# A two-layer graph kernel: head and tail reordered, filler matmuls, and the last weights and last sum moved to VectorE

**Profile.** How to read it: one execution, slowest core, us unless ns; L and a number is a source line. 1 busy time by engine, 2 the same in 40 slices (tenths; PEclk the granted TensorE clock), 3 DMA queues, 4 the chain that set the end, 5 groups by cost and what they waited for, 6 DMA issues and landing times.

```text
span 2467.0 us, 93157 instructions
## 1 busy us (share of the span) xinstructions
PE 2436.7 (99%) x33472; PEld 2391.4 (97%) x33472; DVE 2363.9 (96%) x8910; ACT 2323.6 (94%) x5761; POOL 789.7 (32%) x2058
## 2 busy tenths in 40 slices
PE   7999999999999999999999999999999999999997
PEld 6999999999999999999999999999999999999997
DVE  7999999999999999999999999999999999999996
ACT  7999999999999999999999999999999999999996
POOL 2233333332333333323333333233333332333332
PEclk9999999999999999999999999999999999999999
DMA  0000000000000000000000000000000000000000
GB/s 24 6 9 4 9 9 4 9 7 6 9 4 9 9 4 9 8 5 9 4 9 9 4 9 8 5 9 4 9 9 4 9 8 5 9 4 9 9 1 5
DMA packets 38467, 17.64 MB, mean 7 GB/s; under 512 B 4528, under 2 KB 38448, under 8 KB 38448
## 3 DMA queue, kind: packets, MB, share of 16 engines
q1 hardware_dynamic: 37584, 17.06, 2.4%
q10 hardware_dynamic: 864, 0.33, 0.1%
HBM read 13.18 MB, written 4.19 MB: 7 GB/s over the span
## 4 chain that ended last, share of the span: by engine, by line
PE 98%; ACT 1%; issue 0%; DVE 0%; POOL 0%; DMA 0%; SPq 0%; POOLq 0%; DVEq 0%
PE ring L670 74%; PE contr L686 20%; PE contr L695 1%; PE misc L715 1%; PE misc L716 1%; PE misc L707 1%; PE misc L703 1%; ACT a L568 0%; ACT h L559 0%; PE misc L711 0%; DMA betar<-in_beta 0%; SPq L233 0%; DVE h L397 0%; DVE st L405 0%; POOL l0rs L269 0%
## 5 line engine op out<-in xcount | busy, mean ns | idle before, releaser
L670 PE MATMUL ring<-w2m,h 128*128 128x128 f32 x16384 | 1897.8, 276 | 2.4 <-DVE h L397 2.4
L670 PEld LDWEIGHTS ring<-w2m,h 128*128 128x128 f32 x16384 | 1862.5, 192 | 16.0 <-issue 15.8
L405 DVE BATCH_NORM_STATS2 st<-a 128x6 f32<-128x256 f32 x4096 | 1436.1, 410 | 75.2 <-ACT a L568 63.6
L559 ACT ACTIVATE h<-uv 128x128 f32<-128x128 f32 x4096 | 1313.2, 411 | 0.1
L568 ACT ACTIVATE a<-ring 128x1024 f32<-128x1024 f32 x1024 | 1141.4, 1115 | 111.1 <-PE ring L670 111.1
L397 DVE TENSOR_SCALAR h<-uv 128x128 f32<-128x128 f32 x4096 | 953.6, 289 | 2.7 <-ACT uv L576 2.7
L686 PE MATMUL contr<-a,z 128*32 128x128 f32 x16384 | 501.7, 278 | 6.7 <-POOL z L305 6.7
L686 PEld LDWEIGHTS contr<-a,z 128*32 128x32 f32 x16384 | 465.1, 108 | 23.1 <-POOL z L305 6.9
L289 POOL TENSOR_TENSOR nw<-y,var 128x64 f32<-128x64 f32 x128 | 46.0, 360 | 824.1 <-ACT y L594 824.1
L278 POOL TENSOR_SCALAR sq<-st,b2len,sums 128x64 f32<-128x64 f32 x128 | 92.2, 721 | 244.7 <-DVE st L405 244.7
L328 POOL TENSOR_SCALAR eprs<-epmv 128x1 f32<-128x1 f32 x64 | 18.8, 294 | 246.4 <-DVE epmv L451 246.4
(11 more groups left out here) (63 smaller groups left out, 847.8 us busy)
## 6 DMA issues: line engine op xcount, KB each, us to landing
nodes<-in_x SPq DMA_DIRECT2D x64, 64.0 KB, 1.7
adjn<-in_adj SPq DMA_DIRECT2D x64, 64.0 KB, 1.9
adjt<-in_adj_t SPq DMA_DIRECT2D x64, 64.0 KB, 1.8
out<-adjn SPq DMA_DIRECT2D x64, 64.0 KB, 1.6
ident<-in_ident ACTq DMA_DIRECT2D x1, 64.0 KB, 2.1
w0t<-in_w_t ACTq DMA_DIRECT2D x1, 64.0 KB, 2.3
b0r<-in_b ACTq DMA_DIRECT2D x1, 64.0 KB, 2.9
w2raw<-in_w SPq DMA_DIRECT2D x1, 64.0 KB, 2.8
```

Of the source, the lines that this page charges most:

```text
L405: last = ve.bn_stats(st[:, n0:n0 + 2, :].rearrange("p e c -> p (e c)"), a[:, g, 2 * b * HID:2 * b * HID + 2 * HID])
L559: last = ac.activation(h[:, p % HRING, half * UNITS + e, :], uv[:, late, 1, :], ACT.Relu, bias=uv[:, late, 0, i:i + 1])
L670: last = pe.matmul(ring[:, 2 * TURN[p] + half, HID * e:HID * (e + 1)], h[:, p % HRING, half * UNITS + e, :], w2m[:, :], start=True, stop=True)
```

**Timings so far.**

| | before |
|---|---|
| median of 3 runs | 2469.62 us |
| profiled execution: time, span | 2469.01 us, 2467.0 us |
| PE, PEld, DVE, ACT, POOL busy | 2436.7, 2391.4, 2363.9, 2323.6, 789.7 us |
| share of the chain that ended last | PE 98%, ACT 1%, all others under 1% |
| products (L670): 16384 matmul instructions | 1897.8 us busy |
| contraction (L686): 16384 matmul instructions, 128 in each half graph | 501.7 us busy |
| first product of the first graph starts | at 18.52 us |
| last product of the last graph ends | at about 2447.5 us |
| granted TensorE clock, 2447.5 to 2454.2 us | 0.80 |
| granted TensorE clock, 2454.2 to 2458.0 us | 0.50 |
| granted TensorE clock, 18.4 to 30 us | 1.00 |

**Reference program.**

```python
def gnn0(X, A, W, b):                      # A: 64 x 128 x 128
    A_hat = A + eye(N)
    d = (sum(A_hat, -1) + 1e-6) ** -0.5
    support = einsum('bnm,bmf->bnf', d[:, :, None] * A_hat * d[:, None, :], X)
    return relu(einsum('bnf,of->bno', support, W) + b)

def gnn1(x, adj, W1, b1, W2, b2, gamma, beta):
    hi, hj = x @ W1[:H], x @ W1[H:]
    h = relu(hi[:, :, None, :] + hj[:, None, :, :] + b1)
    y = layernorm(h @ W2 + b2) * gamma + beta      # one row for each pair (i, j)
    return einsum('bij,bijh->bih', adj, y)

x = layernorm(x + gnn0(x, adj, W0, b0))
x = layernorm(x + gnn1(x, adj, W1, b1, W2, b2, gamma, beta))
```

**Change tried.** In the head, GpSimd works out the degrees ahead of its wait for the constants, VectorE runs the first graph's first-layer chain ahead of its work on `w2` and `b2` (with `make_x1` in the middle of that work), GpSimd makes the first LayerNorm's factor ahead of that of `b2`, ScalarE's table load comes after its DMA issues, `adjn` is loaded ahead of `nodes`, and the clearing of `st` is gone. TensorE gets filler matmuls (`warm`) whose result nobody reads: 6 after `linear`, 5 after `project`, 18 after the last product. In the tail, the second half's weights, the last sum and the last scaling go from GpSimd to VectorE. In every graph GpSimd now adds the beta term to `x1` early (`side`), which leaves one sum for after `ep_gamma` in place of two. The diff, with context lines cut:

```diff
         ep_gamma = sem("ep_gamma")
-        ep_x1 = sem("ep_x1")
+        ep_side = sem("ep_side")
         ep_sum = sem("ep_sum")
...
         N_CONST_L0 = 6 * 16
-        N_FILLED = 4
+        N_FILLED = 3
...
                 b0_ = b - 1
+                sy.dma_start(adjn[:, ds(at, 1), :], adj[ds(b0_, 1), :, :].rearrange("b n f -> n b f")).then_inc(loaded, 16)
                 sy.dma_start(nodes[:, ds(at, 1), :], x[ds(b0_, 1), :, :].rearrange("b n f -> n b f")).then_inc(loaded, 16)
-                sy.dma_start(adjn[:, ds(at, 1), :], adj[ds(b0_, 1), :, :].rearrange("b n f -> n b f")).then_inc(loaded, 16)
                 sy.dma_start(adjt[:, ds(at, 1), :], adj_t[ds(b0_, 1), :, :].rearrange("b n f -> n b f")).then_inc(loaded, 16)
...
-            def scale_beta(s, at):
+            def side(s, at):
+                after_earlier(gp, ep_done, s - 1)
                 gp.tensor_tensor(ep[:, 0, :], betar[:, :], rsum[:, ds(at, 1)].broadcast_to([N, HID]), ALU.mult).then_inc(ep_beta, 1)
-            def combine(s, at):
+                gp.wait_ge(ep_beta, s)
+                gp.wait_ge(x1_kept, s)
+                gp.tensor_tensor(ep[:, 2:3, :], ep[:, 0:1, :], nodes[:, ds(at, 1), :], ALU.add).then_inc(ep_side, 1)
+            def combine(s):
                 gp.wait_ge(ep_gamma, s)
-                gp.wait_ge(x1_kept, s)
-                gp.tensor_tensor(ep[:, 2:3, :], ep[:, 1:2, :], nodes[:, ds(at, 1), :], ALU.add).then_inc(ep_x1, 1)
-                gp.wait_ge(ep_x1, s)
-                gp.wait_ge(ep_beta, s)
-                gp.tensor_tensor(ep[:, 3, :], ep[:, 2, :], ep[:, 0, :], ALU.add).then_inc(ep_sum, 1)
-            def finish(s, at):
+                gp.wait_ge(ep_side, s)
+                gp.tensor_tensor(ep[:, 3, :], ep[:, 2, :], ep[:, 1, :], ALU.add).then_inc(ep_sum, 1)
+            def final_rstd(s):
                 wait_apart(gp, ep_aggr, s)
...
                 gp.tensor_tensor(eprs[:, 1:2], eprs[:, 0:1], neghalf[:, :], ALU.pow).then_inc(ep_rstd, 1)
-                gp.tensor_tensor(ep[:, 2, :], ep[:, 3, :], epmv[:, 0:1].broadcast_to([N, HID]), ALU.subtract).then_inc(ep_centred, 1)
+            def finish(s, at):
+                final_rstd(s)
+                gp.tensor_tensor(ep[:, 0, :], ep[:, 3, :], epmv[:, 0:1].broadcast_to([N, HID]), ALU.subtract).then_inc(ep_centred, 1)
                 gp.wait_ge(ep_rstd, s)
                 gp.wait_ge(ep_centred, s)
-                gp.tensor_tensor(adjn[:, ds(at, 1), :], ep[:, 2:3, :], eprs[:, 1:2].unsqueeze(1).broadcast_to([N, 1, HID]), ALU.mult).then_inc(ep_done, 1)
+                gp.tensor_tensor(adjn[:, ds(at, 1), :], ep[:, 0:1, :], eprs[:, 1:2].unsqueeze(1).broadcast_to([N, 1, HID]), ALU.mult).then_inc(ep_done, 1)
...
                     variance(s - 1, 1)
-                    scale_beta(s - 1, back)
+                    side(s - 1, back)
                     newton(s - 1, 1)
...
                 if not first:
-                    combine(s - 1, back)
+                    combine(s - 1)
                     finish(s - 1, back)
+            degree(1, 1)
             gp.wait_ge(consts_l0, N_CONST_L0)
-            degree(1, 1)
             scale_x(1, 1)
+            layer0_rstd(1)
             gp.wait_ge(b2s, 3)
...
             gp.tensor_tensor(b2len[:, 1:2], b2len[:, 0:1], neghalf[:, :], ALU.pow).then_inc(b2len_ready, 1)
-            layer0_rstd(1)
             keep_x1(1, 1)
...
             end = BATCH % SLOTS
-            raw_variance(BATCH, 1)
-            variance(BATCH, 1)
-            scale_beta(BATCH, end)
-            newton(BATCH, 1)
-            weights(BATCH, 1, end)
-            weights_by_node(BATCH, 1)
-            combine(BATCH, end)
-            finish(BATCH, end)
+            side(BATCH, end)
+            final_rstd(BATCH)
...
-            ve.memset(st[:, :, :], 0.0).then_inc(filled, 1)
+            row_sums(1, 1)
             ve.wait_ge(filled, N_FILLED)
-            row_sums(1, 1)
+            ve.wait_ge(consts_l0, N_CONST_L0)
+            scale_linear(1)
+            residual(1, 1)
+            layer0_stats(1)
+            layer0_aggr(1)
             ve.wait_ge(consts, N_CONST)
...
             ve.tensor_scalar(sums[:, 3:4], sums[:, 2:3], HID * EPS, None, ALU.add).then_inc(w2s, 1)
+            make_x1(1)
             ve.wait_ge(b2len_ready, 2)
...
-            ve.wait_ge(consts_l0, N_CONST_L0)
-            scale_linear(1)
-            residual(1, 1)
-            layer0_stats(1)
-            layer0_aggr(1)
-            make_x1(1)
             ve.wait_ge(uv_early, 1)
...
                 take_stats(PAIRS - 1, part)
+            k, n0 = half_no(BATCH, 1), HALFN
+            end = BATCH % SLOTS
+            ve.wait_ge(wn_ready, k - 1)
+            ve.wait_ge(a_stat, BATCH * PAIRS)
+            ve.tensor_scalar(sq[:, :], st[:, n0:n0 + HALFN, 1], b2len[:, 2:3], sums[:, 3:4], ALU.mult, ALU.add).then_inc(sq_ready, 1)
+            ve.wait_ge(sq_ready, k)
+            ve.tensor_tensor(var_raw[:, :], sq[:, :], st[:, n0:n0 + HALFN, 2], ALU.add).then_inc(raw_ready, 1)
+            ve.wait_ge(raw_ready, k)
+            ve.tensor_scalar(var[:, :], var_raw[:, :], 1.0 / HID, EPS, ALU.mult, ALU.max).then_inc(var_ready, 1)
+            ve.wait_ge(y0_ready, k)
+            ve.tensor_tensor(nw[:, 0, :], y0[:, :], var[:, :], ALU.mult).then_inc(nw_q, 1)
+            C = HALF // COLG
+            adj_v = adjt[:, ds(end, 1), :].rearrange("p o (q r) -> p (o q) r", q=COLG)[:, :, C * UNITS:2 * C * UNITS]
+            ve.tensor_tensor(nw[:, 3, :].rearrange("p (c q e) -> p q c e", q=COLG, e=UNITS), adj_v.rearrange("p q (c e) -> p q c e", e=UNITS),
+                             y0[:, :].rearrange("p (c q e) -> p q c e", q=COLG, e=UNITS), ALU.mult).then_inc(nw_w, 1)
+            ve.wait_ge(nw_q, k)
+            ve.tensor_tensor(nw[:, 1, :], nw[:, 0, :], y0[:, :], ALU.mult).then_inc(nw_r, 1)
+            ve.wait_ge(nw_r, k)
+            ve.tensor_scalar(nw[:, 2, :], nw[:, 1, :], -0.5, 1.5, ALU.mult, ALU.add).then_inc(nw_c, 1)
+            ve.wait_ge(nw_w, k)
+            ve.wait_ge(nw_c, k)
+            z_v = z[:, ZW * HALFN:2 * ZW * HALFN].rearrange("p (u r) -> p u r", r=ZW)[:, :, ZP:ZW]
+            ve.tensor_tensor(z_v, nw[:, 3, :].unsqueeze(2), nw[:, 2, :].unsqueeze(2), ALU.mult).then_inc(w_ready, 1)
+            ve.tensor_tensor(wn[:, :, C:2 * C, :], nw[:, 3, :].rearrange("p (c q e) -> p q c e", q=COLG, e=UNITS),
+                             nw[:, 2, :].rearrange("p (c q e) -> p q c e", q=COLG, e=UNITS), ALU.mult).then_inc(wn_ready, 1)
             sum_row(BATCH)
...
             scale_gamma(BATCH)
+            ve.wait_ge(ep_gamma, BATCH)
+            ve.wait_ge(ep_side, BATCH)
+            ve.tensor_tensor(ep[:, 3, :], ep[:, 2, :], ep[:, 1, :], ALU.add).then_inc(ep_sum, 1)
             end_stats(BATCH)
             end_aggr(BATCH)
+            ve.wait_ge(ep_rstd, BATCH)
+            ve.tensor_scalar(adjn[:, end, :], ep[:, 3, :], epmv[:, 0:1], eprs[:, 1:2], ALU.subtract, ALU.mult).then_inc(ep_done, 1)
...
-            ac.preload_act_table_set("natural_log_exp_and_others")
             for dst, src in ((ident[:, :], ident_in), (w0t[:, :], w0_t),
...
                 ac.dma_start(dst, src).then_inc(consts_l0, 16)
+            ac.preload_act_table_set("natural_log_exp_and_others")
             ac.wait_ge(consts_l0, N_CONST_L0)
...
         def _(pe):
+            def warm(count, turn):
+                for n in range(count):
+                    pe.matmul(ring[:, 2 * turn, 0:128], ident[:, :], ident[:, :], start=True, stop=True)
             def products(s, p, base):
...
             linear(1)
+            warm(6, 0)
             transpose_x1(1)
             project(1)
+            warm(5, 0)
             pe.wait_ge(w2s, 6)
...
             iteration(BATCH, False, True)
+            pe.wait_ge(a_moved, BATCH * PAIRS - 3)
+            warm(18, TURN[PAIRS - 4])
             contract_half(BATCH, 1)
```

**Effect.** The kernel needs nearly the same time, 0.21% less.

The kernel takes 2464.23 us (median of 14 runs, 2462.6 to 2465.37), beside 2469.0 us for the kernel before, also 14 runs. The ratio is 0.9979 with a 95% interval of 0.9972 to 0.9986: 5 us, or 0.21%, faster. The profiled execution took 2464.31 us with a span of 2462.4 us.

The account below looks back on a forecast made before the run. TensorE was taken to bound the kernel from first product to last (98% of the chain of waits). Tail 4.5 us plus head 1.8 us made 6.3 us, 2469.6 to 2463.3 us, range 2460.8 to 2466.3.

Parts of the forecast that it names:

- the head: Start of the kernel, up to 18.5 us: degree, first-layer chain and fillers together give 1.8 us.
- the tail: End of the kernel, after 2447.5 us: weights, clock, one sum and one fused scaling together give 4.5 us.
- Weights on VectorE: Tail: the last weights' steps leaving GpSimd take 0.2 to 0.25 us each against 0.4 to 0.5: minus 1.5 us.
- Full clock for the last contraction: Tail: 18 fillers keep the clock at full, so the last contraction's 5.76 us falls to 3.9: minus 1.8 us.
- One sum and one fused scaling on VectorE: Tail: one sum replaces two on GpSimd, minus 0.7 us; one scaling replaces the last subtraction and multiplication, minus 0.5 us.
- the chain to `x1`: Head: it no longer queues behind the w2 work, though x1 queues behind part of it; about 0.9 us in all.
- its part from the degree: Head: the degree's two steps move under the constants' load: minus 0.8 us.
- Fillers in the head: Head: fillers quicken the first products, at most about 1.1 us, counted as 0.9 us.
- ScalarE hides most of the first product's cold start: Head: ScalarE is nearly full, idle only 0.75 us before its second move, limiting the fillers to about 1.1 us.
- The middle: Between head and tail: only GpSimd's sums move, GpSimd is busy 32% of the span, and nothing shortens the TensorE-bound stretch.
- the way to a slower kernel: Woven stretch: reordered GpSimd work or fillers delay a wait 0.1 us a graph, ending near 2470.5 to 2475 us; slower 0.04.

**Why the prediction held, and where it was off.**

The forecast was 2463.3 us, range 2460.8 to 2466.3, with 4.5 us from the tail and 1.8 us from the head. The kernel takes 2464.23 us. Of the 6.3 us forecast 4.8 came: the tail as forecast, the head hardly at all. The range held because it had room for losing most of the head.

**The main cause of the gain: the tail, 4.6 us.** From ScalarE's move of the last product to the end the profile has 14.8 us in place of 19.4, and the kernel with the old head and the new tail (and the early beta sum) had the same 14.8 us and ran at 0.9982 of before, beside 0.9979 for the whole change. Term by term:

- Weights on VectorE, forecast 1.5 us: measured 1.46. The size came out better than its working. I had counted eight steps in all, at 0.4 to 0.5 us on GpSimd. The rows have eight on GpSimd beside ScalarE's two, of 0.24 to 0.44 us each, 2.72 us together; on VectorE the same eight are 0.20 to 0.32 us, 1.91 us together. The other 0.65 us is mostly shorter gaps between the steps.
- Full clock for the last contraction, forecast 1.8 us: the contraction went from 5.69 to 3.85 us. With the fillers taken out of the changed kernel it took 5.24 us in place of 3.91, so the fillers as such are worth 1.3 us. The other 0.5 us does not follow the length of the wait: the kernel before took 5.76 us after 6.73 us of idling, and the kernel before with only the early beta sum 5.08 us after 6.93. It is likely how long the clock stayed down in one execution or another, and each of these is a single profile. The granted clock was 0.50 (1.2 GHz) at its start without fillers and 1.00 (2.4 GHz) with them. The Trainium skill's TensorE: Matmul & The Clock Gate (Part 1: The HAM clock gate) says that the throttled state is the default and activity releases it, and that the point of the transition varies from run to run; the rows agree with both, with full clock behind the fillers and 5.08 to 5.76 us for the same contraction without them.
- One sum and one fused scaling on VectorE, forecast 0.7 and 0.5 us: measured 0.74 and 0.54.

**The step that failed: the head, forecast 1.8 us.** At the first contraction 0.7 us of it stands, at the start of the last product's move nothing. I followed the chain to `x1` (forecast 0.9 us earlier, measured 13.62 to 12.71; of its part from the degree, forecast 0.8 us, 0.68 came) and took it that the rest would follow. I did not ask what GpSimd would be running beside the `w2` work once that was moved behind `x1`. GpSimd clears `z` right after it keeps `x1`, for 3.54 us, and two VectorE `tensor_scalar` rows of the work on `w2` and `b2` (`b2dir` and `b2len`), 0.29 and 0.21 us before, took 3.76 and 3.56 us and ended with it. The centred weights `w2m`, which every product needs, came at 17.96 us in place of 11.34, and the first product started 0.3 us later than before, not earlier. The 0.7 us at the first contraction is no win of the new order: ScalarE moved the first product 0.22 us later than before, and only the second one, 2.15 us behind it in place of 2.98, came earlier. The old head beside the new tail had 2.16 us there too. With only that clearing moved to the start of the program, `b2dir` and `b2len` took 0.29 and 0.20 us, the first product started at 16.36 us, and the kernel ran 2461.98 us, 0.9971 of before. From the start of `x1s` to the first product it is 4.90 us in all three kernels with the old head, 6.12 to 6.13 us in the three with the new head and the late clearing, and 3.89 us with only the clearing moved.

The same clash was in the trace of the kernel before, and could have been seen. Its instructions of the `h` tiles between 16 and 20 us (shortest, median and longest ns):

```profile
L397 DVE TENSOR_SCALAR h<-uv x12: 268/273/1267, 16.7 to 19.7; 128x128 f32<-128x128 f32 x12
```

```profile
16.70 1.27 DVE L397 TENSOR_SCALAR h<-uv 128x128 f32<-128x128 f32 x1 [2.72 <-ACT uv L576]
```

The first `h` tile took 1267 ns in place of 273, while the clearing ran from 14.35 to 17.89 us. So the first product waited for the end of the clearing in both kernels. An earlier `x1` moved that end by 0.67 us, but behind it lay only VectorE's `h` tiles before (0.63 us to the first product), and the rest of the work on `w2` and the `h` tiles after (1.62 us). The old order had hidden most of the clearing: ScalarE's four tiles for the first product were ready only at 18.03 us, so the clearing cost the kernel before at most 0.5 us there. The Trainium skill's SBUF — State Buffer (Who interferes with whom) says that VectorE's copies and `tensor_scalar`, in a mode that takes both ports, share a port pair with GpSimd, that whoever issues first has it for the whole instruction and that the other fully blocks. The rows agree on the block. On the order they differ: `b2dir`'s row starts at 13.54 us, while GpSimd's copy of `x1` ran (13.45 to 13.74) but ahead of the clearing (13.68), and it came through only at the end of the clearing.

**Fillers in the head, forecast 0.9 us: nothing in this kernel.** VectorE's wait left TensorE idle for 3.21 us behind them, the granted clock of 18.8 to 22.4 us was 0.53, and without the fillers the first contraction started at 50.9 us beside 51.0 with them. With the clearing early they were worth 0.5 to 0.6 us there (48.5 beside 49.1 us), by a faster transpose and projection. That ScalarE hides most of the first product's cold start held where VectorE came in time: with the clearing early ScalarE had no idle time before its first move, fillers or not. In the changed kernel it waited 2.15 us for the first product.

**The middle, forecast no change.** Of the head's 0.7 us nothing is left at the last product in the profiled execution. The early beta sum alone, put into the kernel before, raised VectorE's `h` tiles by 13.6 us in 1900, and its profile has a middle 0.8 us longer; its ratio was 0.9998. I had named the reordered GpSimd work as the way to a slower kernel, at 0.1 us a graph (over 64 graphs that is 6.4 us and ends at 2469.7 us, not at the 2470.5 to 2475 that I gave); what shows is 0.01, and it rests on a single profile of the kernel before. The sum of the profiles is tail 4.6, head 0.7, middle -0.7: 4.6 us, the difference of the two spans.

**What to carry to other kernels.**

Before work is moved in time, look at what the neighbour on the shared port runs at the new time: one long GpSimd clearing turned two rows of VectorE, 0.3 us and less, into one wait of 3.8 us, so that the first product came 0.3 us later although `x1` came 0.9 us earlier, and moving it to an idle stretch won 2.3 us. An instruction whose longest time is several times its median (1267 beside 273 ns) is a sign to look for. Where a short burst of matmuls at the end of a program must wait for other engines, fillers can hold the clock for it: here those that reached to 1.26 us ahead of the burst won 1.3 us, and those with a wait of 3.21 us behind them won nothing.

**What the runs showed that I had not expected.**

- `b2len`, a `tensor_scalar` on one element a row, is shown with 3.56 us too: it stands behind the blocked `b2dir` and its row begins when it is issued, so two long rows are one wait.
- The fillers after the projection came as 10 matmul instructions in 1.28 us, those after `linear` as 12 in 2.75 us: 0.13 beside 0.23 us each. At equal work that is a rise of the clock between them, yet the granted clock in the rows of the head is 1.00 all along. In the kernel before, the first product's 16 instructions took 22.31 - 18.52 = 3.79 us, also beside a granted clock of 1.00. With the clearing early the first product's 16 instructions took 1.84 us, beside the same 1.00. So in these heads, ahead of the first drop in the rows, the time of the matmuls told the level and the granted clock did not.
- In the tail one wait of 1.26 us between the fillers and the contraction cost no clock: it was 1.00 from 2450 us on.
